# Copies of the old rows moved from ScalarE to VectorE in a fused four-block convolution kernel

**Trace summary.** The page is one execution under the profiler, slowest core; times in us unless marked ns, Lnnn a source line. Parts: engine busy times, 40 slices in busy tenths (PEclk is TensorE's granted clock), DMA queues, the critical chain, the costliest instruction groups (busy, mean ns, idle before and its releaser), DMA issues. The chain is left out here.

```text
span 2083.9 us, 74278 instructions
## 1 busy us (share of the span) xinstructions
PE 1921.3 (92%) x30402; PEld 1068.4 (51%) x30402; DVE 1305.3 (63%) x2746; ACT 1288.6 (62%) x2824; POOL 999.1 (48%) x1104
## 2 busy tenths in 40 slices
PE   7699999999999999799973899999999989999996
PEld 6366666666667666465641333434444433333332
DVE  8588888888888888734245546665555544444443
ACT  7477777777777777522225777666666656665651
POOL 0688888878888888596008533322121111111100
PEclk9799999999999999889995899999999999999998
DMA  9011111111111111134556677854444434444435
GB/s 378 17 34 51 57 42 58 43 54 59 41 57 42 57 58 41 67 84 105 130 154 219 210 232 228 267 170 135 137 138 137 139 107 123 116 129 124 115 94 141
DMA packets 224832, 239.03 MB, mean 115 GB/s; under 512 B 125680, under 2 KB 192496, under 8 KB 224496
## 3 DMA queue, kind: packets, MB, share of 16 engines
q1 hardware_dynamic: 223344, 233.88, 36.3%
q10 hardware_dynamic: 1152, 0.39, 0.1%
HBM read 87.63 MB, written 89.65 MB: 85 GB/s over the span
## 5 line engine op out<-in xcount | busy, mean ns | idle before, releaser
L1467 POOL TENSOR_SCALAR x_res<-x_res,l_scale,l_shift 128x384 f32<-128x384 f32 x192 | 139.3, 726 | 605.8 <-PE banks L1927 600.8
L1885 PE MATMUL banks<-x_res,l_taps 128*32 128x384 f32 x3456 | 313.4, 493 | 7.1 <-ACT l_r L1535 6.9
L1900 PE MATMUL banks<-x_res,l_taps 128*32 128x384 f32 x3456 | 306.8, 486 | 1.5 <-ACT x_res L1550 1.0
L595 DVE TENSOR_REDUCE at_top<-banks 128x8 f32<-128x512 f32 x288 | 196.7, 683 | 87.0 <-PE banks L691 69.9
L525 ACT ACTIVATE at_prob<-at_prob 128x512 f32<-128x512 f32 x288 | 180.8, 628 | 107.4 <-DVE at_prob L599 107.4
L453 POOL TENSOR_TENSOR at_by_cos<-at_plain,at_tables 128x512 f32<-128x512 f32 x146 | 187.7, 1286 | 123.7 <-ACT at_plain L504 123.4
L549 ACT ACTIVATE at_prob_t<-banks 128x512 f32<-128x512 f32 x288 | 170.8, 594 | 103.4 <-PE banks L704 103.4
L1546 ACT ACTIVATE x_res<-x_res 96x384 f32<-96x384 f32 x144 | 75.6, 525 | 243.3 <-issue 233.4
L599 DVE TENSOR_TENSOR at_prob<-banks,at_top 128x512 f32<-128x512 f32 x288 | 199.3, 692 | 32.1 <-DVE at_top L595 2.8
L464 POOL TENSOR_TENSOR at_qk<-at_by_cos,at_swapped 128x256 f32<-128x256 f32 x292 | 207.0, 730 | 11.4
L1885 PEld LDWEIGHTS banks<-x_res,l_taps 128*32 128x32 f32 x3456 | 119.1, 110 | 178.2 <-issue 178.2
(11 more groups left out here) (178 smaller groups left out, 3236.2 us busy)
## 6 DMA issues: line engine op xcount, KB each, us to landing
x_res<-both SPq DMA_DIRECT2D x78, 768.0 KB, 5.1
l_rows<-l_r SPq DMA_DIRECT2D x736, 48.0 KB, 2.0
both<-x_res SPq DMA_DIRECT2D x44, 768.0 KB, 3.8
at_k_bd<-at_qk SPq DMA_DIRECT2D x584, 32.0 KB, 1.9
load_raw<-in_x SPq DMA_DIRECT2D x36, 512.0 KB, 6.3
out<-x_res SPq DMA_DIRECT2D x22, 768.0 KB, 4.6
both<-c_y SPq DMA_DIRECT2D x64, 240.0 KB, 3.6
both<-x_res SPq DMA_DIRECT2D x36, 384.0 KB, 3.6
```

The lines of the kernel that those rows point to most:

```text
L595: nc.vector.reduce_max(top[p][:, :].rearrange("p (b h) -> p b h", b=2), src, AX.X)\
L1885: last = nc.tensor.matmul(grid(acc(k)[block_rows(c), :]), e[kind_of(k)][:, dy + 1, dx, :], a[:, k % A_RING, rows_, dx:dx + SIDE], start=(d ...
L1900: last = nc.tensor.matmul(grid(acc(k)[block_rows(c), :]), d[kind_of(k)][:, i, dx, block_rows(c)], of[i][:, groups(k), dx:dx + SIDE], start ...
```

**Starting point.**

- median of 3 runs: 2084.34 us (2083.56 to 2085.72)
- the profiled execution, its own time: 2085.72 us
- span in the trace: 2083.9 us
- mean granted TensorE clock: 0.966
- PE (TensorE matmul) busy: 1921.3 us, 92%
- DVE (VectorE) busy: 1305.3 us, 63%
- ACT (ScalarE) busy: 1288.6 us, 62%
- POOL (GpSimd) busy: 999.1 us, 48%

**Task.**

```python
def _L2_conv_ref(x, w1, b1, w2, b2, w3, b3):      # _L3_conv_ref is the same
    def step1(A, i):                               # 1x1, 128 -> 32 channels
        Z = _conv(A, w1, 'VALID') + b1
        A = lax.dynamic_update_slice(A, Z, (0, 0, 0, i * EXPAND))
        return (A, None)
    def step2(A, i):                               # 3x3, 128 -> 32 channels
        Z = _conv(A, w2, 'SAME') + b2
        A = lax.dynamic_update_slice(A, Z, (0, 0, 0, i * EXPAND))
        return (A, None)
    def step3(A, i):                               # 1x1, 128 -> 1 channel
        Z = _conv(A, w3, 'VALID') + b3
        A = lax.dynamic_update_slice(A, Z, (0, 0, 0, i))
        return (A, None)
    A = x
    A, _ = lax.scan(step1, A, jnp.arange(depth_batch))   # depth_batch = 4
    A = jax.nn.relu(A)
    A, _ = lax.scan(step2, A, jnp.arange(depth_batch))
    A = jax.nn.relu(A)
    A, _ = lax.scan(step3, A, jnp.arange(CHANNELS))
    return A + x

x = x + _L0_conv_ref(_gn(x), ...)
x = x + _L1_conv_ref(_gn(x), ...)
x = x + _L2_conv_ref(_gn(x), ...)
x = x + _L3_conv_ref(_gn(x), ...)
```

**Change tried.** The eight copies per strip that `keep_old` makes for blocks 1 and 2 go from ScalarE to VectorE. VectorE's own `keep_old`, which does the same with `tensor_copy`, is called for them too, at four places of its list. Buffers, data and semaphores stay as they are.

```diff
-            def keep_old(k, q, parts):
-
-                if not has(k):
-                    return
-                act.wait_ge(s["a"], STRIP_T * (k + 1))
-                wait(act, delta[q], k - OLD_RING[q] + 1)
-                for i in parts:
-                    last = nc.scalar.activation(grid(old[q][block_rows(i), k % OLD_RING[q], :]),
-                                                a[block_rows(q), k % A_RING, 1 + i:1 + i + 3 * TR + 1:TR, inner],
-                                                ACT.Copy)
-                if parts[-1] == BLOCKS - 1:
-                    last.then_inc(old_kept[q], 1)
-
             for k in steps:
                 at = STRIP_T * k
                 spread(k - 2, 1)
                 keep_a(at + TILE_LEAD)
                 keep_r(k - 2, 1)
                 work_relu(k, 0)
-                keep_old(k, 1, (0, 1))
                 keep_a(at + TILE_LEAD + 1)
-                keep_old(k, 1, (2, 3))
                 spread(k - 3, 2)
                 keep_a(at + TILE_LEAD + 2)
                 keep_r(k - 3, 2)
                 work_relu(k, 1)
-                keep_old(k, 2, (0, 1))
                 spread(k, 0)
                 if k in norm_at:
                     norm_root(norm_at[k])
                 keep_r(k, 0)
                 keep_r(k - 4, 3)
                 keep_a(at + TILE_LEAD + 3)
-                keep_old(k, 2, (2, 3))
                 work_relu(k, 2)
@@ VectorE @@
                 work_count(k - 1, 2)
                 if k in norm_at:
                     norm_a(norm_at[k])
+                keep_old(k, 1, (0, 1))
                 if k in norm_at:
                     norm_b(norm_at[k])
                 update(at + 1)
                 keep_out(at)
                 find_delta(k - 3, 2)
+                keep_old(k, 1, (2, 3))
                 shift_below(k - 3, 2)
                 if k in norm_at:
                     norm_c(norm_at[k])
                 update(at + 2)
                 keep_out(at + 1)
+                keep_old(k, 2, (0, 1))
                 find_delta(k, 0)
+                keep_old(k, 2, (2, 3))
                 shift_below(k, 0)
                 update(at + 3)
                 keep_out(at + 2)
```

**Estimate beforehand.** TensorE was taken to bound the stage. Waits regained (-4.5 us) and norm-step delays (+1.5 us) summed to -3 us, from 2084.3 to 2081.3 us, range 2075.5 to 2087.5.

**Effect.** New time over old: 1.0073, so slower.

The changed kernel takes 2099.93 us (median of 4 runs, 2096.39 to 2104.03) against 2085.03 us before, a ratio of 1.0073 with a 95% interval of 1.0053 to 1.0093. It is slower by about 15 us, outside the range predicted.

A forecast was written before the change was run, and what follows sets the result against it.

The forecast's parts named there:

- TensorE bounds the stage, and only its waits can change: In the changed stage, TensorE is busy 59.84 and 59.71 us of 60 in two quiet stretches; only its waits move.
- VectorE has room for the copies, at 377 ns each, 145 us in all: Over the stage, VectorE takes 384 copies, going from about 10.6 to 13.6 us of a 19.4 us step, not the bound.
- 4 to 5 us of TensorE's wait for the r copies come back: In the early steps, TensorE waits 6.9 us for r copies ScalarE makes late; 4 to 5 us of that returns.
- The delta comes about 0.1 us late, inside the slack of the r copies: Before block 0's delta, two copies (0.75 us) meet VectorE idle times of 0.68 us; about 0.1 us late, within slack.
- In the steps with a group norm the new copies delay its chain on VectorE, 1 to 2 us in all: In eight norm steps, copies delay norm_b and norm_c by some 0.3 us; a few stall TensorE, 1 to 2 us.
- The strongest other way, the delayed delta pushes spread and both r copies past the next strip's taps, 2092 us: At the next strip's first matmuls, 0.25 us in 48 steps costs 12 us, less 4.5 gained: 2092 us; slower 0.18.

**Why the prediction was wrong.**

The forecast was no measurable change with a small gain, 2084.3 to 2081.3 us. The change made the kernel slower by 15 us (ratio 1.0073, 1.0053 to 1.0093).

**The main cause.** The moved copies make VectorE late at the deltas (new minus old of 32 channels), and a chain without slack begins there: the delta on VectorE, its spreading on ScalarE, ScalarE's two relu copies out of the banks, and the next strip's matmuls, which need the bank that the second relu copy frees. In the kernel before, in the first of the two blocks, TensorE started these matmuls 0.14 us behind the end of that relu copy in all 14 strips from 1410 to 1655 us, the same gap as where it is seen waiting for it. Its waits for the relu copies went from 6.9 to 19.5 us. Two things make VectorE late: two copies stand directly ahead of the delta of block 0, and in the early steps copies are held up by GpSimd's wide add.

The table gives what TensorE lost (+) or gained (-) against the kernel before in two stretches, each matmul compared with the same one, in one execution of each kernel. The last add ends at 1378 us. Ahead of 1100 us, where all these kernels do the same, single executions are up to 6 us apart, so a difference of 2 or 3 us in the first column is not sure.

| kernel | 1200 to 1400 us | 1400 to 1700 us |
|---|---|---|
| the change | +9.2 us | +10.3 us |
| the change, first two copies of block 2 behind the delta of block 0 | +0.4 | -1.8 |
| that pair alone on VectorE, ahead of the delta | -2.7 | +3.8 |
| the four copies of block 1 alone on VectorE | +11.7 | +0.6 |
| the kernel before, add cut to 8 of 768 columns | +2.9 | -0.1 |
| the copies of block 1 alone on VectorE, add cut | -0.8 | +0.6 |
| the change, add cut | -3.0 | +10.2 |

**The order on VectorE** is behind the late half, with the add or without it. The pair alone ahead of the delta costs 3.8 us there and the copies of block 1 alone 0.6 us; all eight copies cost 10.3 us. With all eight copies on VectorE but the first two of block 2 moved behind the delta of block 0, the kernel took 2085.89 us (1.0003, 0.9988 to 1.0018), with VectorE's busy time nearly the same (1471.0 us against 1481.2).

**GpSimd's add** is behind the early half. A pair of 32x384 copies takes 2.27 us beside GpSimd's 128x768 add of 1.83 us, and 0.71 us without it. With that add cut in both kernels, the copies take 368 ns each from 1200 to 1410 us in place of 639, and the change costs 3.8 us in place of 15. With the copies of block 1 alone on VectorE the kernel lost 10 us (1.0048), all in these steps, and nothing with the add cut (0.9974 against 0.9977 of its base). The stretched pair stands ahead of VectorE's update of the output tile, for which TensorE now waits 3.8 us, and of the delta of block 2. That makes ScalarE's spreading late, and with it the relu copy that frees TensorE's next bank.

The Trainium skill has the rule for this in SBUF — State Buffer, "Who interferes with whom": VectorE in a two-port mode and GpSimd share a pair of ports, and "Whoever issues first gets the shared pair for the whole instruction; the other fully blocks". The trace agrees: the 26 copies that began while an add ran all ended 0.21 or 0.22 us after its end. That they run in a two-port mode is read from this alone. The same section says that ScalarE never waits on another engine there, and that VectorE outside those modes with one SBUF input doesn't contend. Before the change ScalarE's pair took 1.06 us, and VectorE's `update` from a bank 0.54 us, beside an add of 1.83 us, as elsewhere.

**The two don't add up.** Cutting the add leaves 3.8 us of the loss, moving the pair behind the delta leaves 0.6 us, and the kernel with the pair alone on VectorE, ahead of the delta, took 2.5 us more than the kernel before (1.0012, 0.9999 to 1.0024). A late VectorE hurts in the early steps only if something also stands on the rest of the way to the relu copies: this pair, or ScalarE's own pair ahead of its spreading. With neither, the wait for the relu copies was 3.0 us from 1200 to 1410 us, less than the 6.9 us before, which paid for the 3.2 us of waiting for the update.

Point by point:

- *TensorE bounds the stage, and only its waits can change*: right. Its busy time stayed (1921.3 and 1920.7 us), and the listed waits grew by 14.2 us.
- *VectorE has room for the copies, at 377 ns each, 145 us in all*: the mean was mis-sized, and the room was not the question. They took 170.0 us, 443 ns each, with 639 ns in the early steps and 357 ns from 1410 to 1655 us. The 377 ns are the mean of VectorE's own copies of block 0 from 1300 to 1900 us, a stretch in which none of them meets an add, only GpSimd's shorter scaling. Over the whole trace of the kernel before, the longest two took 1.88 and 1.90 us, beside an add, against a median of 0.352 us. The price was there to be read.
- *4 to 5 us of TensorE's wait for the r copies come back*: wrong. The wait went from 6.9 to 19.5 us. The term counted what ScalarE is rid of and left out that the same chain begins with a delta on VectorE. With the pair moved behind the delta, most of it did come: the wait fell from 6.9 to 3.0 us.
- *The delta comes about 0.1 us late, inside the slack of the r copies* (ScalarE's relu copies out of the banks): this step failed, and it is the main one. There was no slack: in the early steps TensorE already waited 6.9 us for these very copies, and after them it started 0.14 us behind their end in every strip up to 1655 us. The lateness was too small as well. It compared 0.75 us of copies with a mean idle time of 0.68 us, taken over the strips of both blocks. The groups of the kernel before, apart, first from 1410 to 1655 us (first block), then from 1725 to 2030 us (last block):

```profile
L1747 DVE SCALAR_TENSOR_TENSOR x_res<-banks,p_b,x_res 128x384 f32<-128x384 f32 x14 | 8.6, 618 | 7.0 <-PE banks L1885 7.0
```

```profile
L1747 DVE SCALAR_TENSOR_TENSOR x_res<-banks,p_b,x_res 128x384 f32<-128x384 f32 x16 | 9.9, 618 | 14.5 <-PE banks L1885 14.5
```

  That is 0.50 us and 0.91 us. In the last block, 0.7 us of copies fit, and after 1725 us nothing was lost. In the first they don't: in one such step, the delta starts 0.77 us behind the start of TensorE's last correction matmuls (`fold`) in place of 0.26, so 0.5 us late and not 0.1.
- *In the steps with a group norm the new copies delay its chain on VectorE, 1 to 2 us in all*: not seen. TensorE's waits for that chain's first result are 41.3 us before and 40.8 us after.
- *The strongest other way, the delayed delta pushes spread and both r copies past the next strip's taps, 2092 us*: this is the way it went, but it was put at half of what came. It counted 0.25 us in each of 48 strips. TensorE waits for them 25 times, 0.78 us on average, up to 2.4 us. With the add cut none is over 0.8 us; the prediction didn't have the add.

**What to carry to other kernels.**

Before moving a float32 SBUF copy from ScalarE to VectorE, look at what GpSimd does at that moment: a copy of 0.35 us became one of up to 1.99 us beside an add of 1.83 us. In a list that an engine works in order, put work that nobody waits for behind the step that starts a chain to the bound engine, not ahead of it; moving one call (two copies) by one place was worth nearly the whole 15 us. Read slack in each phase by itself; a mean over two phases (0.68 us) held in neither of them (0.50 and 0.91 us). Compare the gap between the end of the chain and the start of what waits for it with the gap where a wait is seen: here 0.14 us in both, so no slack. And look at the longest of a group of instructions, not only its mean: 1.9 us against 0.35 us showed the blocking before any copy was moved.

**What was not expected of the hardware.**

The blocking shows only on some operations of VectorE. Beside the add the SBUF copies went from 0.71 us a pair to 2.27 us, while `bn_stats` (0.56 us) and the operation with one operand in a bank (0.54 us) kept their lengths. ScalarE's copies of the same size, 39 of which begin beside an add in the kernel before, all took 0.52 to 0.53 us.

Cutting the add made the kernel before itself faster, by 0.23% (0.11% to 0.36%), though it has few copies on VectorE that meet it. Matched matmul by matmul, the gain isn't in the steps from 1200 us on (2.2 us lost there). It lies ahead of them: 5.2 us from 1100 to 1200 us, in the first steps of the stage, and 7.3 and 6.6 us in the other two kernels with the add cut, while the kernels with the full add gain 2.8 us at most there. Which wait it comes from stays open.
